# Lists of pairs, the last expert's low part and the final sums of a fused decoder layer, placed anew

**Profiler page.** How to read it: one execution, slowest core, us unless ns; L and a number is a source line. 1 busy time by engine, 2 the same in 40 slices (tenths; PEclk the granted TensorE clock), 3 DMA queues, 4 the chain that set the end, 5 groups by cost and what they waited for, 6 DMA issues and landing times.

```text
span 1170.8 us, 24166 instructions
## 1 busy us (share of the span) xinstructions
PE 1008.7 (86%) x7400; PEld 826.9 (71%) x7400; DVE 824.0 (70%) x3265; ACT 655.1 (56%) x2251; POOL 505.6 (43%) x640
## 2 busy tenths in 40 slices
PE   5999999999899999989999989865988895898870
PEld 3788887777787777777778777653776774687650
DVE  7667667768668777876876786784676756578772
ACT  2566765676576666667667667632633342343542
POOL 6300102513440650461343165356658855566762
PEclk9999999999899999999999999877898987899995
DMA  6001101120310311212021013121322123226664
GB/s 197 13 9 34 35 10 37 46 74 11 55 55 11 65 38 55 53 31 73 11 56 55 20 44 102 65 61 42 96 82 64 62 92 55 74 82 216 205 191 130
DMA packets 74275, 79.19 MB, mean 68 GB/s; under 512 B 23772, under 2 KB 62849, under 8 KB 74154
## 3 DMA queue, kind: packets, MB, share of 16 engines
q1 hardware_dynamic: 64458, 57.06, 17.0%
q0 software_dynamic: 9696, 20.61, 5.9%
HBM read 58.62 MB, written 19.02 MB: 66 GB/s over the span
## 4 chain that ended last, share of the span: by engine, by line
PE 51%; DVE 18%; POOL 13%; ACT 8%; issue 6%; DMA 3%; another core or an unknown queue 1%; DVEq 0%; ACTq 0%; POOLq 0%; SPq 0%
PE proj_bank L1672 11%; PE proj_bank L1684 5%; PE acc L1724 5%; PE prob_bank L1736 4%; PE score_bank L1698 4%; PE prob_bank L1708 4%; PE acc L1909 4%; POOL pair_table L737 2%; ACT big L868 2%; POOL pair_out L779 2%; DVE big L1161 2%; POOL big L774 2%; DMA big<-y_rows,token_of 1%; PE proj_bank L1934 1%; DVE big L1137 1%
## 5 line engine op out<-in xcount | busy, mean ns | idle before, releaser
L1672 PE MATMUL proj_bank<-wx 128*128 128x512 f32 x768 | 214.3, 415 | 15.0 <-ACT big L854 10.8
L868 ACT ACTIVATE big<-big,neg_max 128x128 f32<-128x128 f32 x512 | 198.5, 392 | 26.2 <-DVE neg_max L1141 25.9
L1672 PEld LDWEIGHTS proj_bank<-wx 128*128 128x128 f32 x768 | 136.0, 190 | 54.6 <-ACT big L854 14.6
L847 ACT ACTIVATE big<-proj_bank 128x512 f32<-128x512 f32 x128 | 76.2, 595 | 149.8 <-PE proj_bank L1672 148.7
L705 POOL TENSOR_SCALAR_AFFINE_SELECT early<-early 128x512 f32<-128x512 f32 x32 | 22.4, 698 | 283.4 <-ACT early L904 283.2
L1161 DVE COPY big<-prob_bank 128x512 f32<-128x512 f32 x128 | 88.0, 688 | 55.4 <-PE prob_bank L1708 51.6
L1137 DVE CUSTOM_DVE_ANT_0 big<-score_bank,mask 128x128 f32<-128x128 f32 x512 | 117.6, 284 | 3.6 <-remote 2.1
L1684 PE MATMUL proj_bank<-wx 128*128 128x256 f32 x726 | 112.2, 291 | 3.0 <-ACT big L847 3.0
L779 POOL DMA_INDIRECT pair_out<-big,output_of x78 | 81.8, 1048 | 67.2 <-ACT big L1018 58.1
L1708 PE MATMUL prob_bank<-ident,big 128*128 128x128 f32 x512 | 80.9, 282 | 25.2 <-DVE oT_lo L1097 23.6
L1684 PEld LDWEIGHTS proj_bank<-wx 128*128 128x128 f32 x726 | 95.4, 191 | 9.1 <-ACT big L847 3.4
(11 more groups left out here) (278 smaller groups left out, 2359.3 us busy)
## 6 DMA issues: line engine op xcount, KB each, us to landing
early<-maxima SPq DMA_DIRECT2D x32, 256.0 KB
early<-pair_out SPq DMA_DIRECT2D x16, 512.0 KB, 6.3
big<-in_x_dram SPq DMA_DIRECT2D x8, 512.0 KB
x_res<-in_x_dram SPq DMA_DIRECT2D x8, 512.0 KB, 3.4
x_res<-in_ctx_dram SPq DMA_DIRECT2D x8, 512.0 KB, 3.4
early<-in_ctx_dram SPq DMA_DIRECT2D x32, 128.0 KB, 2.8
y_rows<-early SPq DMA_DIRECT2D x8, 512.0 KB, 3.3
early<-y_rows SPq DMA_DIRECT2D x8, 512.0 KB, 5.4
```

Source lines behind the costliest of these rows:

```text
L868: act.activation(probs[:, k, h, :], probs[:, k, h, :], ACT.Exp, bias=neg_max[:, k, h:h + 1], scale=ATT_SCALE, accum_out=row_sum[:, k, h:h ...
L1672: last = pe.matmul(proj_bank[:], w[q][:, c, col:col + P], xT_[:, c, :], start=(k == 0), stop=(k == 3 * KC - 1))
```

**Starting point.**

| | us |
|---|---|
| median of 3 runs (1166.09 to 1175.78) | 1172.12 |
| the profiled execution | 1172.84 |
| its span | 1170.8 |
| PE / VectorE (DVE) / ScalarE (ACT) / POOL busy | 1008.7 / 824.0 / 655.1 / 505.6 |
| share of the chain that ended last: PE / DVE / POOL / ACT | 51% / 18% / 13% / 8% |
| `list_pairs` of group 6, eight indirect DMAs on POOL | 874.20 to 886.69 |
| `list_pairs` of group 7, eight indirect DMAs on POOL | 977.74 to 992.68 |
| one of these DMAs, with the 0.30 before it | 1.27 |
| PE busy in 890 to 900 | 6.48 |
| an expert's low part on DVE (expert 6) | 1.22 + 0.60 |
| last instruction of PE ends, span ends | 1141.5, 1170.8 |

**Task.**

```python
x = _layernorm(x + attn(x))            # 16 heads of 64, each token sees up to 128 before it in its sequence
x = _layernorm(x + mlstm(x, ctx, ctx)) # 4 heads, gated matrix memory, per-head norm
...
# mixture of experts, 8 experts of width 256, the best 2 for each token
logits = flat @ router_weight.T + router_bias
scores = jax.nn.softmax(logits, axis=-1)
topk_vals, topk_idx = jax.lax.top_k(scores, K)
gu = jnp.einsum('th,ehf->tef', flat, gate_up_proj) + gate_up_bias
gate = jnp.minimum(gu[..., :I], LIMIT)
up = jnp.clip(gu[..., I:], -LIMIT, LIMIT)
act = (up + 1.0) * gate * jax.nn.sigmoid(gate * ALPHA)
down = jnp.einsum('tei,eih->teh', act, down_proj) + down_bias
x = _layernorm(x + jnp.einsum('teh,te->th', down, w))
```

**Patch.** It has three parts. The low part of expert 7 goes from POOL (slot 128) to DVE (slot 129), the first gathers go ahead of the attention's norm scales on POOL, and DVE lowers the first two blocks' rows ahead of what else it has in slot 130. The lists of groups 6 and 7 are no longer written in two runs of four DMAs between slots' work, but by twos behind the steps 17 to 20 and 41 to 44, and part 1's list is read back behind step 46 rather than before step 39. The sums of groups 6 and 7 run behind the last step in halves of two sequences, from the loads to the stores, with two sets of statistics tiles.

```diff
@@ -68,18 +68,21 @@
 
 
 EXPERT_SLOTS = ((0, 66), (1, 82), (2, 113), (3, 117), (4, 120), (5, 124), (6, 125), (7, 128))
-VECTOR_EXPERT = 6
+VECTOR_EXPERTS = ((6, 125), (7, 129))
+POOL_EXPERTS = E - len(VECTOR_EXPERTS)
 FIRST_STEP_SLOT = 130
 SOURCE_SLOTS = ((0, SLOTS - 2), (1, ALL_SLOTS - 1))
 NAME_SLOTS = ((0, SLOTS + 1), (1, ALL_SLOTS - 1))
-LIST_SLOTS = ((0, SLOTS), (1, ALL_SLOTS - 1))
+LIST_SLOT = SLOTS
 TAKE_SLOT = SLOTS
 LEAD = 2
 LIST_STEP = FIRST_BLOCK[1] - 6
+PAIR_STEPS = ((GROUPS - 2, 17), (GROUPS - 1, LIST_STEP - 8))
+LIST_LOAD_STEP = LIST_STEP - 3
 FIRST_SUM = FIRST_BLOCK[1] + 5
 SUM_STEPS = [FIRST_SUM + 3 * g for g in range(PARTS[0][1])]
-SUM_STEPS += [NB + 2 + 3 * k for k in range(GROUPS - PARTS[0][1])]
-ALL_STEPS = SUM_STEPS[-1] + 5
+ALL_STEPS = NB + 2
+TAIL = PARTS[0][1]
 
 
 def part_of_group(j):
@@ -114,7 +117,12 @@
 
 def sums_at(i, piece):
 
-    return [g for g in range(GROUPS) if SUM_STEPS[g] + piece == i]
+    return [g for g in range(TAIL) if SUM_STEPS[g] + piece == i]
+
+
+def half_at(g, h):
+
+    return TAIL + 2 * (g - TAIL) + h
 
 
 def stand_apart(eng, passed):
@@ -313,9 +321,9 @@
         output_of = sb("output_of", [P, NB], I32)
         share_of = sb("share_of", [P, NB])
         e_stats = sb("e_stats", [P, GS, 6])
-        e_mv = sb("e_mv", [P, GS, 2])
-        e_rstd = sb("e_rstd", [P, GS])
-        e_shift = sb("e_shift", [P, GS])
+        e_mv = [sb(f"e_mv{k}", [P, GS, 2]) for k in range(2)]
+        e_rstd = [sb(f"e_rstd{k}", [P, GS]) for k in range(2)]
+        e_shift = [sb(f"e_shift{k}", [P, GS]) for k in range(2)]
 
         def x_buf(i):
             return big[:, (i % NX) * DM:(i % NX + 1) * DM]
@@ -362,6 +370,9 @@
         NY = 3
         first_sums = [grid(early, k * GS * DM, GS, DM) for k in range(NY)]
         other_sums = [[grid(early, (NY + 2 * k + c) * GS * DM, GS, DM) for c in range(2)] for k in range(NR)]
+
+        def half(h):
+            return slice(h * GS // 2, (h + 1) * GS // 2)
 
         def sums(g):
             return first_sums[g % NY], *other_sums[g % NR]
@@ -412,6 +423,7 @@
         pair_stored = [sem(f"pair_stored{k}") for k in range(2)]
         fetched = [sem(f"fetched{k}") for k in range(NX)]
         out_stored = [sem(f"out_stored{k}") for k in range(NV)]
+        half_loaded = [sem(f"half_loaded{k}") for k in range(NR)]
         r_loaded = [sem(f"r_loaded{k}") for k in range(NR)]
         y_stored = [sem(f"y_stored{k}") for k in range(NY)]
 
@@ -595,26 +607,42 @@
                     sp.dma_start(sums(g)[c], pair_out[c * TOKENS + g * GT:c * TOKENS + (g + 1) * GT, :]
                                  .rearrange("(s p) d -> p s d", p=P)).then_inc(r_loaded[g % NR], 16)
 
+            def load_half(g, h):
+                if g == TAIL and h == 0:
+                    for k in range(NV):
+                        sp.wait_ge(out_stored[k], out_stores(k, NB))
+                if h == 0:
+                    sp.wait_ge(y_stored[g % NY], 16 * (g // NY))
+                first = g * GT + h * GT // 2
+                for c in range(2):
+                    at_ = c * TOKENS + first
+                    sp.dma_start(sums(g)[c][:, half(h), :], pair_out[at_:at_ + GT // 2, :]
+                                 .rearrange("(s p) d -> p s d", p=P))\
+                        .then_inc(r_loaded[g % NR] if h == 0 else half_loaded[g % NR], 16)
+
+            def store_half(g, h):
+                sp.wait_ge(S["y_done"], GS * g + half(h).stop)
+                sp.dma_start(rows_of(out, g)[:, half(h), :], sums(g)[0][:, half(h), :])\
+                    .then_inc(y_stored[g % NY], 16)
+
             def store(g):
                 sp.wait_ge(S["y_done"], GS * (g + 1))
                 sp.dma_start(rows_of(out, g), sums(g)[0]).then_inc(y_stored[g % NY], 16)
 
-            late = PARTS[1][0]
-            for g in range(late + NR):
+            for g in range(GROUPS):
                 load_y2(g)
-                if g < late:
+                if g < TAIL:
                     load_pairs(g)
                 if g >= NR:
                     store(g - NR)
-            for g in range(late, late + NR):
-                load_pairs(g)
-            for g in range(late + NR, GROUPS):
-                load_y2(g)
-                load_pairs(g)
-            for g in range(late, GROUPS):
-                store(g)
+            for g in range(TAIL, GROUPS):
+                for h in range(2):
+                    load_half(g, h)
+            for g in range(TAIL, GROUPS):
+                for h in range(2):
+                    store_half(g, h)
             for k in range(NY):
-                sp.wait_ge(y_stored[k], 16 * len(range(k, GROUPS, NY)))
+                sp.wait_ge(y_stored[k], 16 * sum(1 + (g >= TAIL) for g in range(k, GROUPS, NY)))
         @block.gpsimd
         def _(pool):
             pool.memset(ident[:], 0.0).then_inc(S["consts"], 1)
@@ -725,15 +753,15 @@
                 root(pool, S["l_scale"], 4 * j, l_rstd[:], l_mv[:, :, 1], eps_all[:], minus_half[:])
                 norm_shift(pool, S["l_scale"], 4 * j + 2, l_shift[:], l_mv[:, :, 0], l_rstd[:], S["pool_passed"])
 
-            def list_pairs(j, c):
-
-                if c == 0:
+            def list_pairs(j, first, n):
+
+                if first == 0:
                     pool.wait_ge(S["place_i_ready"], j + 1)
                     pool.wait_ge(S["share_ready"], 4 * (j + 1))
                     if j == 0:
                         pool.wait_ge(S["setup_loaded"], 16)
-                for s in range(GS):
-                    k = c * GS + s
+                for k in range(first, first + n):
+                    c, s = divmod(k, GS)
                     pool.indirect_dma_start(pair_table, bass.IndirectOffsetOnAxis(
                         ap=place_i[:, j % 2, k:k + 1], axis=0), pair[:, j % 2, c, s, :], None)\
                         .then_inc(pair_stored[j % 2], 16)
@@ -787,8 +815,17 @@
 
             def output_scales(g):
                 pool.wait_ge(S["e_mv_ready"], GS * (g + 1))
-                root(pool, S["e_scale"], 4 * g, e_rstd[:], e_mv[:, :, 1], eps_all[:], minus_half[:])
-                norm_shift(pool, S["e_scale"], 4 * g + 2, e_shift[:], e_mv[:, :, 0], e_rstd[:], S["pool_passed"])
+                mv, rstd, shift = e_mv[g % 2], e_rstd[g % 2], e_shift[g % 2]
+                root(pool, S["e_scale"], 4 * g, rstd[:], mv[:, :, 1], eps_all[:], minus_half[:])
+                norm_shift(pool, S["e_scale"], 4 * g + 2, shift[:], mv[:, :, 0], rstd[:], S["pool_passed"])
+
+            def half_scales(g, h):
+                mine = half(h)
+                base = 4 * half_at(g, h)
+                pool.wait_ge(S["e_mv_ready"], GS * g + mine.stop)
+                mv, rstd, shift = e_mv[g % 2][:, mine, :], e_rstd[g % 2][:, mine], e_shift[g % 2][:, mine]
+                root(pool, S["e_scale"], base, rstd, mv[:, :, 1], eps_all[:, mine], minus_half[:, mine])
+                norm_shift(pool, S["e_scale"], base + 2, shift, mv[:, :, 0], rstd, S["pool_passed"])
 
             def slot(n):
                 g, u = divmod(n, UNITS)
@@ -797,16 +834,16 @@
                     add_bias(g)
                 if k in (9, 11, 13, 15) and is_group(j):
                     mask_decays(j, (k - 9) // 2)
-                if u == 1 and 1 <= g <= GROUPS:
-                    attention_scales(g - 1)
                 if n == FIRST_STEP_SLOT - 1:
                     for f in range(LEAD):
                         fetch(f)
+                if u == 1 and 1 <= g <= GROUPS:
+                    attention_scales(g - 1)
                 if n == FIRST_STEP_SLOT:
                     for f in range(LEAD, FETCH):
                         fetch(f)
-                if k in (9, 10) and is_group(j - 1):
-                    list_pairs(j - 1, k - 9)
+                if k in (9, 10) and is_group(j - 1) and j - 1 < PAIR_STEPS[0][0]:
+                    list_pairs(j - 1, GS * (k - 9), GS)
                 if k in (11, 13, 15) and is_group(j):
                     heads(j, (k - 11) // 2)
                 if k == 1 and is_group(j - 1):
@@ -820,16 +857,24 @@
             pool.memset(bias_raw, 0.0).then_inc(S["row_ready"], 1)
             for n in range(ALL_SLOTS):
                 slot(n)
-                for p, m in LIST_SLOTS:
-                    if n == m:
-                        load_lists(p)
+                if n == LIST_SLOT:
+                    load_lists(0)
                 for e, m in EXPERT_SLOTS:
-                    if n == m and e != VECTOR_EXPERT:
+                    if n == m and e < POOL_EXPERTS:
                         lower_expert(e)
                 for i in steps_after(n):
                     step(i)
+                    for j, first in PAIR_STEPS:
+                        if 0 <= i - first < GS:
+                            list_pairs(j, 2 * (i - first), 2)
+                    if i == LIST_LOAD_STEP:
+                        load_lists(1)
                     for g in sums_at(i, 3):
                         output_scales(g)
+
```

(64 more changed lines are left out.)

**Predicted.** PE was taken to stand idle behind POOL, which does lists and gathers, and at the end behind a serial tail. The terms 5 + 2 + 11 + 5 = 23 us gave 1172 - 23 = 1149 us, range 1139 to 1162 us.

**After the run.** Change in run time: -1.4%.

The kernel before took 1173.01 us in the median (1166.09 to 1175.78), the changed kernel 1156.85 us (1152.69 to 1158.92); the ratio is 0.9855, 95% interval 0.9825 to 0.9885. On a second chip it was 1152.20 against 1170.59 us, 0.9858 (0.9824 to 0.9891). So the change brings 1.4%, 16 to 18 us, where 23 were forecast.

The account below looks back on a forecast made before the run.

Parts of the forecast that it names:

- The start: First steps: gathers start about 4 us earlier, PE's 5.71 us wait for DVE mostly goes, group 7's heads still gate; 5 us.
- Group 6's list: From group 6's list to 940 us: POOL is full and its work only changes order; gain of 2 us.
- Group 7's list: Around 980 to 1005 us: PE idle 15.9 us; lists cost POOL 10 us, about half hidden; gain of 11 us.
- The tail: Final sums: halves start perhaps 2.5 us sooner, end with half-sized ACT and store, drop a 2.30 us wait; 5 us.
- The other side: Steps 41 to 44 put POOL about 9 us behind, start stays limited: only tail's 5 us left, or 1175 us.

**Why the prediction was right in its direction and too large in its size.**

The forecast was 1149 us from a sum of 23 us; 1156.85 us were measured (1152.20 us on a second chip), 16 to 18 us faster, ratio 0.9855. The main cause is group 7's list of pairs: with its writes in two runs of four again and the sorted list read back ahead of step 39, the kernel took 1161.85 us against 1152.20 us on the same chip, 9.6 us, more than half of the gain.

**The start: counted as 5 us, measured 6.** It said that gathers would start about 4 us earlier and that TensorE's wait for the low part of the first rows would mostly go. With this part alone undone the kernel took 1160.01 us, 0.9909 of the kernel before instead of 0.9855. From the read-back of the first list to step 16 the kernel before took 91.0 us, the changed one 84.5 and 83.1, and this one 91.4. The first gather is issued 6.4 us behind the read-back instead of 11.7, and the wait fell from 5.71 to 1.02 us; ahead of it TensorE's first transposition now waits 1.72 us for expert 7's low part on VectorE, where it waited 3.07 us for the gather. The gain survives the stretch behind it.

**Group 6's list: counted as a gain of 2 us, measured as a loss of about 3 us in its stretch.** This is the step that failed. It said that POOL is full there in any case, so that moving the writes by a few slots only changes their order. That holds from 887 us on, behind the last of these writes in the kernel before. But they began at 874.20 us, just when POOL had little else to do. The changed kernel leaves that time idle, 5.60 us at a stretch, and writes from 880.58 us on, when POOL has no gap left but the 0.30 us between two DMAs. POOL in its timeline:

```profile
868.54 0.98 POOL L802 DMA_INDIRECT big<-y_rows,token_of  x1 [0.30 <-issue]
875.11 0.99 POOL L807 DMA_INDIRECT pair_out<-big,output_of  x1 [5.60 <-ACT big L1063]
...
880.58 0.99 POOL L765 DMA_INDIRECT pair_table<-pair,place_i  x1 [0.30 <-issue]
881.88 0.97 POOL L765 DMA_INDIRECT pair_table<-pair,place_i  x1 [0.30 <-issue]
882.86 0.65 POOL L733 TENSOR_SCALAR_AFFINE_SELECT early<-early 128x512 f32<-128x512 f32 x1
```

Steps 16 to 25 took 48.5 and 47.1 us instead of 44.5; with these lists alone put back they took 44.2 us, and with them moved out of the stretch, behind steps 30 to 36, 37.8 us. Against the 2 us that were counted that is 5 us, most of the 5 to 7 us by which the whole fell short. Whether putting them back makes the whole kernel faster is open: its ratio of 0.9847 (0.9805 to 0.9888) can't be told from 0.9855.

**Group 7's list: counted as 11 us, measured as 7.5 and 9.4 us in its steps and 9.6 us in the whole.** The mechanism was right. Reading the list back behind step 46 lets POOL's stores of output rows and gathers of token rows run on while the writes land; with the writes alone put back in two runs of four, steps 40 to 50 took 46.1 us, and with the read-back put back too, 52.1 us. The read-back still waited, 3.24 us and on the second chip 2.37 us, where 1 to 2 were counted. What was undersized most is the price of the writes that remain. The forecast charged their 10 us on POOL, half hidden by a lead of five gathers, but not that gathers land later among them. The DMA view of the changed kernel, 988 to 1012 us with the writes and 1020 to 1040 us without (issues by line, count, median us from issue to landing):

```profile
big<-y_rows,token_of POOLq DMA_INDIRECT x6, 5.2
pair_out<-big,output_of POOLq DMA_INDIRECT x5, 6.1
```

```profile
pair_out<-big,output_of POOLq DMA_INDIRECT x7, 2.4
big<-y_rows,token_of POOLq DMA_INDIRECT x7, 2.7
```

A gather takes 2.5 us longer, a store of rows 3.7 us. That the lead hides that much less, and that this makes up the missing 1.4 to 3.5 us, is argued from these rows; no run takes the late landing away alone. TensorE's waits in the changed kernel from 980 to 1025 us (total us, times, longest):

```profile
PE score_bank L1980 <- DMA big<-y_rows,token_of: 4.5, 2, 2.8
```

In the kernel before the same wait was 15.8 us (975 to 1020 us).

**The tail: counted as 5 us, measured 4.2 and 4.5 us, one half of it from the halves and one half from the second set of tiles.** It said that halves start 2.5 us sooner, that they end with an activation and a store of half the size, and that the wait of 2.3 us for the first group's norm goes. From the start of the last block's step to the end of the last activation the kernel before took 35.3 us, the kernel with whole groups again but the second set of statistics tiles kept 33.1 us, and the changed kernel 31.1 and 30.7 us. So the second set, which took that wait away, brings 2.2 us, and the halves 2.0 and 2.4 us. The halves' share is all in the sooner start: the first sum begins 17.9 and 17.6 us behind that start instead of 20.1. From there to the last activation's end it takes 13.2 us with halves and 13.0 us with whole groups, so the half-sized activation (1.09 instead of 2.07 us) brings nothing. The chain through POOL runs four times instead of twice, and its short operations hardly get cheaper with half the columns:

```profile
1148.70 0.20 POOL L143 TENSOR_TENSOR e_shift<-e_mv,e_rstd 128x2 f32<-128x2 f32 x1
...
1149.09 0.22 POOL L146 TENSOR_SCALAR e_shift<-e_shift 128x2 f32<-128x2 f32 x1 [0.20 <-POOL e_shift L143]
```

On 4 columns the same two took 0.20 and 0.23 us, and the power, the longest of the chain, fell only from 1.04 to 0.71 us. The half-sized store brought nothing that shows: from the last activation to the end of the span it was 4.4 us in the changed kernel and 4.4 us in the kernel before.

**The other side.** The strongest way to a slower kernel was that POOL would fall behind at steps 41 to 44 and TensorE stall at each gather and at the read-back, and that group 7's work would keep the start as slow as it was. POOL does fall behind, at 5.1 us a step, and TensorE's lead over the kernel before shrinks from 19.9 us at step 44 to 9.4 us at step 50; but the stalls that are gone were larger, 15.8 us against 4.5. At the start the gain stayed.

**What to carry to other kernels.**

Before moving work on an engine, look not at how busy that engine is over the stretch but at where its gaps lie: work that stood in a gap and is moved behind it becomes new work. When a group of small scattered writes has to be read back, put useful work between the last write and the read; by the length of the steps that gained 6 us here, and spreading the writes 1 to 3 us. Cutting a serial tail into halves gains what the first half starts sooner (2 us here) and no more when a chain of short operations has to run twice as often. And moving work out of a full stretch is worth something only if it lands where nothing waits: 9.3 us went out of one stretch and 8.2 us came back in the next two.

**What the runs showed of the hardware that was not expected.**

Small scattered writes slow the gathers that share the software DMA queue with them. In the changed kernel from 988 to 1012 us, with eight list writes of 128 pairs of two 4-byte words, the DMA engines were busy 0.38 of the time for 54 GB/s; from 1020 to 1040 us, without them, 0.26 for 86 GB/s. That POOL issues its DMAs back to back there is not the reason: in the kernel before it does so from 1000.4 to 1011 us without a list write, and the rows land as fast as elsewhere (DMA view, issues by line, count, median us from issue to landing):

```profile
pair_out<-big,output_of POOLq DMA_INDIRECT x4, 2.4
big<-y_rows,token_of POOLq DMA_INDIRECT x4, 2.7
```

Among the list writes they took 6.1 and 5.2 us. The trace agrees with the Trainium skill, "DMA: Bandwidth & Descriptors", Specifications, that transfers under 512 B fall below line rate.

A small operation can take several times as long beside another engine. VectorE's (DVE's) two integer operations on the token numbers (128x55) took 1.20 and 1.19 us in the kernel before, while POOL was making expert 7's low part, and 0.19 us each in the changed kernel, where POOL did not. The timeline of the kernel before:

```profile
788.98 1.20 DVE L1430 TENSOR_SCALAR token_of<-output_of 128x55 int32<-128x55 int32 x1
...
790.09 1.27 POOL L749 TENSOR_TENSOR wx<-raw,wx 128x512 fp32r<-128x512 f32 x1
790.21 1.19 DVE L1435 TENSOR_SCALAR token_of<-token_of 128x55 int32<-128x55 int32 x1
```

POOL's first piece ended at 790.13 us and its second at 791.36 us, and DVE's two operations ended 0.05 and 0.04 us behind them. In turn POOL's power on 4 columns took 2.14 us beside DVE's low part, 2.03 us beside DVE's sums in the tail of the kernel before, and 1.04 to 1.05 us in most other places. The Trainium skill, "GPSIMD Engine Reference", Specifications, has the two engines share their way into SBUF, with contention when a DVE instruction has two SBUF inputs or runs in a 2-port mode. The power's cases are of the first kind; DVE's integer operations have one input, no row shows their mode, and that the sharing is what held them is argued there, not shown.
